# Mask and norm weight by broadcast DMA, a new order of stack fills, and lag 2 in a cross-attention and ternary FFN kernel

## The chip, the cores and the metric

The kernel runs as one program on the 8 cores of one Trainium2 chip. Each core takes 2 of the 16 batches and shares nothing with the others. The metric is the device time in microseconds (us) of the slowest core.

## What is computed

For each batch, x is 128 rows (channels) of 256 columns. One cross-attention block, then one feed-forward block, each with a residual:

```
q = Wq @ layernorm(x) + bq;  k = Wk @ ctx + bk;  v = Wv @ ctx + bv         # 128 x 256 each
dot[h,t,s] = q[h,:,t] . k[h,:,s] / sqrt(8)                                 # 16 heads of 8 rows
mask = m[t] * m[s];  dot = mask*dot - (1-mask)*1e6
x = x + (softmax_s(dot) * mask) @ v
n = layernorm(x);  h = n * rsqrt(mean(n*n) + eps) * w_norm
value, gate = split(bitlinear(h, w_gv));  out = bitlinear(value*silu(gate), w_out)
y = n + out, added to x                                                     # bitlinear: 8-bit rows, ternary weights
```

The ternary weights are made in the kernel: a mean of absolute values over the whole matrix (two totals, one for w_gv, one for w_out), then rounding to -1, 0, 1.

## The kernel before

**Units.** A unit is four heads of one batch; there are 8 (units 0 to 3 are batch 0). A unit has two pairs of heads. `scores(u, pair)` writes the scores with the query on the partitions; VectorE takes their maxima (`maxima`), splits them into two bf16 parts (`split_maxima`), TensorE transposes them (`transpose_maxima`), VectorE copies the result (`evacuate_maxima`), and SyncE loads it by DMA into two rows of the Q stack (`load_maxima`). Only then `scores_transposed(u, pair)` can run: it writes scores minus maximum with the key on the partitions. ScalarE takes the exponentials (`exponential`, 4 a unit), and `values(u, k)` multiplies them by padded values.

**Stacks.** To keep f32 precision with bf16 products, q and k are cut into three bf16 parts (`full`, `rest`, `low`), and products with 0/1 matrices (`places`) put them on 64 rows for each head, together with rows of the mask and of the maximum. Such a stack holds one slot (four heads) of one batch, for q or k: 16 stacks, each filled by 8 products of 256 columns (`fill_stack`), copied out of PSUM by ScalarE (`evacuate_stack`).

**Setting the order.** Each engine has its own queue in the order of the program text, and semaphores between them. TensorE's order is written out by hand up to unit 3's first scores; then a loop over steps n runs `scores(n, 1)`, `scores_transposed(u, .)` and `values(u-1, .)` with u = n - LAG, and `transpose_maxima(n-1)`. Three stacks of batch 1 are filled in the loop's first step. `weight_total(0)` comes in step `TOTALS_STEP`; it needs the absolute sums of the first four weight cuts (`magnitudes`, ScalarE, two cuts after each of units 1 to 3).

**Opening.** The mask and the norm weight come as one row (`vectors`) and are spread over the partitions by TensorE: a product of `ones` with the row (`spread`, L955), copied by ScalarE into `mask_wn`. `keep_warm` issues products without use. The mask's own rows for the stacks are cut into three parts on GpSimd (`cut_mask`) and spread by `spread_mask_rows`.

**After the attention.** VectorE gathers numerators and denominators (`gather(b, .)`), normalises (`normalise(b, .)`); GpSimd rounds the weight cuts (`round_weights`), VectorE clips them (`clip_weights`). Products of the feed-forward block follow.

Lines of the profile: 955 `spread`, 960 `project`, 971 and 972 `project_values`, 977 `keep_warm`, 984 `spread_mask_rows`, 1012 and 1017 `fill_stack`, 1036 `scores`, 1057 `scores_transposed`, 1072 `transpose_maxima`, 1089 `values`, 1099 `weight_total`, 483 `evacuate_stack`, 499 `magnitudes`, 522 `exponential`, 691 `maxima`, 365 and 368 `round_weights`, 725 `clip_weights`, 733 `gather`.

## Time and profile before

| what | value |
|---|---|
| time, median of 3 runs | 100.28 us (100.25 to 100.42) |
| the profiled execution's own time | 100.59 us |
| its span on the slowest core (core 3) | 99.1 us |
| spans of the 8 cores | 96.1 to 99.1 us |
| TensorE busy | 77.5 us, 78% |
| VectorE, ScalarE, GpSimd busy | 63.6, 49.5 and 35.3 us |

The profile is one execution on the slowest core. The span runs from its first to its last instruction; the execution's time has 1.5 us around it. All times of rows are us from the span's start. Products overlap in the array, so a busy TensorE is not TensorE at its peak.

### The profile page before, as it was taken

Reading aid. Unit: us, or ns where it says so; the run is one execution under the profiler, and the core shown is the slowest. Engines: PE = TensorE matmul, PEld = TensorE weight load, DVE = VectorE, ACT = ScalarE, POOL = GpSimd, SP = SyncE. Lnnn points to the kernel's source line nnn. Section 1 sums busy time; section 2 is a strip of 40 time slices with the busy share of each in tenths; the row PEclk is TensorE's granted clock in tenths of the full one; section 3 lists DMA queues with packets and bytes.
Section 4 is the critical chain, followed back from the end, with each engine's and each line's share of the span. In section 5 each row is a group of like instructions: output and inputs, shape, how many; then the busy total and the mean of one; then the engine's idle time right before and its main releaser. Section 6 shows DMA issues by size and latency. Waiting matters only on the chain.

```text
span 99.1 us, 2073 instructions; the slowest of 8 cores (96.1 to 99.1 us)
## 1 busy us (share of the span) xinstructions
PE 77.5 (78%) x583; PEld 43.5 (44%) x583; DVE 63.6 (64%) x150; ACT 49.5 (50%) x93; POOL 35.3 (36%) x57
## 2 busy tenths in 40 slices
PE   4999999999999886973329817999993761899860
PEld 3545366657667663421124202322481340369530
DVE  2908455298064075982048995998599899993930
ACT  0772212444226654979754796768310680690220
POOL 4198572240000000000005994765654685072000
PEclk9999999999999999999755999556999999759999
DMA  1699999100000000000000000000000000000011
GB/s 12 199 176 154 333 301 362 58 7 3 0 0 2 10 1 1 2 2 7 1 0 0 2 4 1 2 7 0 0 3 0 0 0 0 7 3 0 0 53 53
DMA packets 2338, 4.37 MB, mean 44 GB/s; under 512 B 404, under 2 KB 1556, under 8 KB 2328
## 3 DMA queue, kind: packets, MB, share of 16 engines
q1 hardware_dynamic: 2032, 4.03, 14.5%
q10 hardware_dynamic: 296, 0.21, 0.7%
q8 instruction: 5, 0.08, 0.3%
q14 instruction: 5, 0.04, 0.1%
HBM read 3.95 MB, written 0.26 MB: 43 GB/s over the span
## 4 chain that ended last, share of the span: by engine, by line
PE 62%; ACT 13%; issue 12%; DVE 8%; POOL 1%; DVEq 0%; ACTq 0%; POOLq 0%
PE ps L1012 13%; PE ps L977 9%; PE ps L1089 8%; PE ps L1057 6%; ACT w_ternary L499 6%; ACT probs L522 5%; PE ps L1036 4%; PE ps L1017 4%; PE ps L960 4%; PE ps L955 3%; PE ps L1113 3%; PE ps L971 2%; PE ps L972 2%; PE ps L984 1%; DVE hr L803 1%
## 5 line engine op out<-in xcount | busy, mean ns | idle before, releaser
L522 ACT ACTIVATE probs<-ps 128x512 f32<-128x512 f32 x32 | 17.4, 595 | 9.5 <-PE ps L1057 9.2
L691 DVE TENSOR_REDUCE mneg<-ps 128x4 f32<-128x1024 f32 x16 | 19.4, 1217 | 3.8 <-PE ps L1036 3.7
L365 POOL TENSOR_SCALAR w_raw<-w_raw,winv 128x1024 f32<-128x1024 f32 x6 | 6.7, 1118 | 30.6 <-DVE winv L718 30.6
L977 PE MATMUL ps<-ones 128*128 128x256 bf16 x102 | 15.6, 319 | 1.4 <-POOL ones L308 1.4
L977 PEld LDWEIGHTS ps<-ones 128*128 128x128 bf16 x102 | 11.3, 113 | 5.8 <-issue 3.0
L1089 PE MATMUL ps<-probs,vpad 128*32 128x256 f32 x128 | 13.0, 467 | 0.1
L1057 PE MATMUL ps<-qstk,kstk 64*128 64x256 bf16 x64 | 7.6, 322 | 5.6 <-ACT probs L522 5.6
L705 DVE COPY mT<-ps 16x128 bf16<-16x128 bf16 x8 | 1.7, 210 | 9.7 <-PE ps L1072 9.6
L483 ACT ACTIVATE kstk<-ps 128x512 bf16<-128x512 f32 x8 | 4.8, 597 | 6.1 <-PE ps L1017 6.1
L1057 PEld LDWEIGHTS ps<-qstk,kstk 64*128 64x128 bf16 x64 | 2.5, 102 | 10.8 <-issue 10.6
L1036 PE MATMUL ps<-kstk,qstk 64*128 64x256 bf16 x64 | 6.7, 290 | 0.0
L1017 PE MATMUL ps<-m_row,places_of_rows 128*128 128x256 bf16 x32 | 6.6, 291 | 0.0
L483 ACT ACTIVATE qstk<-ps 128x512 bf16<-128x512 f32 x8 | 4.8, 598 | 3.6 <-PE ps L1017 3.6
L499 ACT ACTIVATE w_ternary<-w_raw 128x1024 bf16<-128x1024 f32 x6 | 6.3, 1055 | 0.0
L1089 PEld LDWEIGHTS ps<-probs,vpad 128*32 128x32 f32 x128 | 3.2, 117 | 5.3 <-issue 5.0
L1113 PE MATMUL ps<-w_ternary,hT 128*128 128x512 bf16 x16 | 4.4, 421 | 1.2 <-ACT hT L545 1.2
L368 POOL TENSOR_SCALAR w_ternary<-w_raw 128x1024 bf16<-128x1024 f32 x4 | 4.3, 1076 | 0.6 <-POOL w_raw L365 0.6
L545 ACT ACTIVATE hT<-ps 128x256 bf16<-128x256 bf16 x2 | 0.8, 384 | 6.8 <-PE ps L1108 6.8
L1108 PE MATMUL ps<-identb,hq 128*128 128x128 bf16 x4 | 0.5, 217 | 4.4 <-DVE hq L810 4.4
L711 DVE TENSOR_REDUCE wtotal<-wsum 128x1 f32<-128x4 f32 (+1 forms) x2 | 0.3, 145 | 5.5 <-ACT w_ternary L499 5.5
L630 DVE MEMSET places<- 128x3072 f32 x1 | 2.6, 2618 | 1.8 <-PEq L1235 1.8
L1099 PE MATMUL ps<-wtotal,ones 128*128 128x1 f32 x4 | 1.1, 355 | 3.2 <-DVE wtotal L711 3.2
(144 smaller groups left out, 155.6 us busy)
## 6 DMA issues: line engine op xcount, KB each, us to landing
w_raw<-in_gv SPq DMA_DIRECT2D x4, 512.0 KB, 9.7
w_raw<-in_wo SPq DMA_DIRECT2D x2, 512.0 KB, 10.3
X<-in_x SPq DMA_DIRECT2D x2, 128.0 KB, 3.7
ctxr<-in_context SPq DMA_DIRECT2D x2, 128.0 KB, 3.5
qstk<-mT SPq DMA_DIRECT2D x16, 2.0 KB
y<-hr SPq DMA_DIRECT2D x2, 128.0 KB, 1.9
wqk<-in_wqk ACTq DMA_DIRECT2D x1, 132.0 KB, 2.9
wv<-in_wv SPq DMA_DIRECT2D x1, 64.0 KB, 4.2
```

The costliest lines, as they stand in the source:

```text
L365: rounded = nc.gpsimd.tensor_scalar(w, w, winv[:, n:n + 1], ROUND, ALU.mult, ALU.add)
L483: nc.scalar.activation((kstk if n == "k" else qstk)[:, b, q].rearrange("p i t -> p (i t)"), bank(STACK_BANK[n][b][q]), ACT.Copy).then_inc( ...
L499: nc.scalar.activation(w_ternary[:, c], w_raw[:, c], ACT.Abs, accum_out=wsum[:, c:c + 1]).then_inc(cut_summed, 1)
L522: nc.scalar.activation(probs[:, u % 3, j:j + heads], ps[:, st_bank(h):st_bank(h) + heads], ACT.Exp).then_inc(exp_ready, heads)
L691: nc.vector.tensor_reduce(mneg[:, u, :, pair, :], src.rearrange("p h (k s) -> p h k s", k=TB), AX.X, ALU.max, negate=True).then_inc(max_re ...
L977: nc.tensor.matmul(bank(where, T), ones[:].bitcast(BF16)[:, 0:P], ones[:].bitcast(BF16), start=True, stop=True)
L1012: nc.tensor.matmul(bank(at, T, half * T), places[:, i, a, q, half], part, start=(a == 0 and half == 0), stop=False)
L1017: last = nc.tensor.matmul(bank(at, T, half * T), mask_places[:, i], m_row[:, b * T:(b + 1) * T], start=False, stop=(half == 1))
L1036: last = nc.tensor.matmul(bank(S_BANK + 2 * pair + p, T, k * T), qstk[own, b, q, pair, k * P:(k + 1) * P], kstk[own, b, q, pair, :], start ...
L1057: last = nc.tensor.matmul(bank(st_bank(h + p), T, k * T), kstk[own, b, q, pair, k * P:(k + 1) * P], qstk[own, b, q, pair, :], start=True, ...
L1089: last = nc.tensor.matmul(region(b, q // 2)[32 * j:32 * j + 32], vblocks[:, b, k, q, 32 * j:32 * j + 32], probs[:, u % 3, j, k * T:(k + 1) ...
L1113: last = nc.tensor.matmul(bank(where), hT[:, b, k, :], wgvT[:, k, at:at + HALF], start=(k == 0), stop=(k == KCH - 1))
```

## The change

- `mask_wn` (mask of both batches and norm weight) is loaded by three DMAs that read one row for all 128 partitions. `spread`, its PSUM banks and ScalarE's copies of them are gone; `qmask` is scaled from SBUF. The six products of `WARM_NORM` are gone. The loads on SyncE's queue have a new order.
- The mask rows are cut on VectorE, GpSimd clears the values earlier, and the first batch's K is cut on VectorE. The second batch's moments and normalising move behind the first maxima.
- `fill_stacks` fills several slots at once and alternates between them. The mask's products use one 32-row strip a slot. The first Q stack is copied by VectorE. The order of fills is new: K 0, 1, 2, Q 0, 1, K 3 before the first scores; the four Q stacks of batch 1 are filled in the loop's first three steps.
- The values of both batches lie in one bank; their bias is one product a batch.
- `LAG` is 2. In a step, `transpose_maxima` comes early, `values(u-1, 0)` and the next scores come before `scores_transposed(u, 0)`, and `weight_total(0)` behind the transposition.
- VectorE splits a unit's maxima right behind them and copies the transposed ones one half-unit later.

```diff
-LAG = 3
+LAG = 2
-WARM_START, WARM_NORM, WARM_HIDDEN, WARM_DOWN = 16, 6, (30, 14), (30, 6)
+WARM_START, WARM_HIDDEN, WARM_DOWN = 16, (30, 14), (30, 6)
...
             sp.dma_start(X[:, 0], x[0]).then_inc(ld_x[0], 16)
             sp.dma_start(ctxr[:, 0], ctx_in[0]).then_inc(ld_ctx[0], 16)
+            sp.dma_start(mask_wn[:, 0], across(vectors_in[:, 0:T])).then_inc(ld_mask[0], 16)
+            sp.dma_start(ctxr[:, 1], ctx_in[1]).then_inc(ld_ctx[1], 16)
+            sp.dma_start(X[:, 1], x[1]).then_inc(ld_x[1], 16)
+            sp.dma_start(mask_wn[:, 1], across(vectors_in[:, T:B * T])).then_inc(ld_mask[1], 16)
             sp.dma_start(wv[:], wv_in).then_inc(ld_wv, 16)
-            sp.dma_start(X[:, 1], x[1]).then_inc(ld_x[1], 16)
-            sp.dma_start(ctxr[:, 1], ctx_in[1]).then_inc(ld_ctx[1], 16)
+            sp.dma_start(mask_wn[:, 2], across(vectors_in[:, B * T:(B + 1) * T])).then_inc(ld_wn, 16)
...
             place_query_parts()
             input_root(0)
-            cut_mask()
-            cut_parts("k", 0)
-            input_root(1)
             clear_values()
             cut_parts("k", 1)
+            input_root(1)
             cut_parts("q", 1)
...
             for step in range(3):
                 moments(0, step)
+            cut_mask()
+            normalise_input(0)
             evacuate("k", 0)
-            normalise_input(0)
-            for step in range(3):
-                moments(1, step)
+            cut_rest("k")
+            cut_low("k")
             evacuate("q", 0)
             cut_rest("q")
             cut_low("q")
-            normalise_input(1)
             evacuate("k", 1)
+            evacuate_first_queries()
...
                 maxima(u, 0)
                 if u == 0:
-                    evacuate("q", 1)
-                if u:
-                    split_maxima(u - 1)
+                    for step in range(3):
+                        moments(1, step)
+                if u > 1:
+                    evacuate_maxima(u - 1)
                 if u == TOTALS_STEP:
                     weight_mean(0)
                 maxima(u, 1)
-                if u:
-                    evacuate_maxima(u - 1)
+                split_maxima(u)
+                if u == 0:
+                    normalise_input(1)
+                    evacuate_maxima(0)
+                elif u == 1:
+                    evacuate("q", 1)
...
+            fill_stacks("k", 0, (0, 1))
+            fill_stacks("k", 0, (2,))
+            fill_stacks("q", 0, (0, 1))
+            pe.wait_ge(full_ready["k"], B)
+            fill_stacks("k", 0, (3,))
             scores(0, 0)
             scores(0, 1)
             pe.wait_ge(stack_set, 2)
+            fill_stacks("q", 0, (2, 3))
+            pe.wait_ge(stack_set, 4)
+            pe.wait_ge(ld_wv, 16)
+            pe.wait_ge(ld_bv, 16)
+            project_values(0)
             scores(1, 0)
+            project_values(1)
             scores(1, 1)
+            transpose_maxima(0)
+            pe.wait_ge(stack_set, 7)
+            fill_stacks("k", 1, (0, 1))
             scores(2, 0)
+            pe.wait_ge(xl_ready, B)
             pe.wait_ge(v_padded, TB * B)
+            project("q", 1)
             pe.wait_ge(stack_set, 9)
+            fill_stacks("k", 1, (2, 3))
 
             for n in range(LAG, UNITS + LAG + 1):
                 u = n - LAG
+                if n < UNITS:
+                    scores(n, 1)
+                if n <= UNITS:
+                    transpose_maxima(n - 1)
                 if n == TOTALS_STEP:
                     weight_total(0)
                 if n == UNITS + 1:
                     weight_total(1)
                 if u:
                     values(u - 1, 0)
                 if n < UNITS - 1:
                     scores(n + 1, 0)
                 if u < UNITS:
+                    scores_transposed(u, 0)
+                if u:
+                    values(u - 1, 1)
+                if u < UNITS:
                     scores_transposed(u, 1)
                 if u == 0:
+                    pe.wait_ge(full_ready["q"], B)
+                    fill_stacks("q", 1, (0,))
+                if u < 3:
+                    pe.wait_ge(max_evacuated, u + 2)
+                    fill_stacks("q", 1, (u + 1,))
```

## Rows read from the trace of the kernel before

**Rows 1.** The page: span, and each engine's busy time.
```profile
span 99.1 us, 2073 instructions; the slowest of 8 cores (96.1 to 99.1 us)
PE 77.5 (78%) x583; PEld 43.5 (44%) x583; DVE 63.6 (64%) x150; ACT 49.5 (50%) x93; POOL 35.3 (36%) x57
```

**Rows 2.** The chain that ended last, in time: start, us, what.
```profile
1.42 3.57 PE ps L977 x16
4.99 1.15 PE ps L955 x2
...
7.29 2.00 PE ps L955 x4
...
10.68 1.39 PE ps L984 x3
...
14.07 1.28 PE ps L1012 x6
...
18.82 0.33 PE ps L1036 x4
```

**Rows 3.** Windows: us, PE, PEld, DVE, ACT, POOL busy, granted clock, DMA, GB/s.
```profile
23.00:35.00 12.00, 11.21 (x87) 7.87 (x85) 4.06 (x9) 5.68 (x12) 0.00 (x0) 1.00 0.01 3
...
41.00:62.00 21.00, 12.08 (x137) 4.58 (x135) 13.40 (x28) 15.43 (x31) 7.22 (x8) 0.83 0.01 2
62.00:72.00 10.00, 10.00 (x88) 3.42 (x85) 8.25 (x21) 6.45 (x13) 6.10 (x8) 0.67 0.01 2
```

**Rows 4.** Timeline of ScalarE: start, us, what, [idle before <-releaser].
```profile
35.91 1.09 ACT L522 ACTIVATE probs<-ps 128x512 f32<-128x512 f32 x2 [1.00 <-PE ps L1057]
...
42.92 1.09 ACT L522 ACTIVATE probs<-ps 128x512 f32<-128x512 f32 x2 [0.64 <-PE ps L1057]
...
43.89 1.06 ACT L499 ACTIVATE w_ternary<-w_raw 128x1024 bf16<-128x1024 f32 x1
...
53.05 1.08 ACT L522 ACTIVATE probs<-ps 128x512 f32<-128x512 f32 x2 [2.21 <-PE ps L1057]
...
68.02 2.29 ACT L522 ACTIVATE probs<-ps 128x512 f32<-128x512 f32 x4 [0.19 <-PE ps L1057]
```

**Rows 5.** Timeline of VectorE, GpSimd and TensorE, 52 to 72.
```profile
52.95 1.11 POOL L365 TENSOR_SCALAR w_raw<-w_raw,winv 128x1024 f32<-128x1024 f32 x1 [30.56 <-DVE winv L718]
...
58.67 1.60 DVE L725 TENSOR_SCALAR w_ternary<-w_ternary 128x1024 bf16<-128x1024 bf16 x2
...
60.69 0.43 DVE L725 TENSOR_SCALAR w_ternary<-w_ternary 128x1024 bf16<-128x1024 bf16 x1
...
62.00 0.48 DVE L733 SCALAR_TENSOR_TENSOR den_swapped<-ps,wqk,den 128x256 f32<-128x256 f32 x1 [0.89 <-POOL den L376]
...
70.07 1.00 DVE L785 SCALAR_TENSOR_TENSOR newton<-root,var 128x1 f32<-128x1 f32 x2
...
71.40 3.45 PE L977 MATMUL ps<-ones 128*128 128x256 bf16 x30
71.58 0.48 DVE L733 SCALAR_TENSOR_TENSOR den_swapped<-ps,wqk,den 128x256 f32<-128x256 f32 x1 [0.50 <-PE ps L1089]
```

**Rows 6.** Opening: one tile's DMA landings, then the timeline of VectorE and GpSimd.
```profile
DMA to landing us min/median/max: 2.7/3.7/4.6
```
```profile
6.57 1.03 POOL L339 TENSOR_TENSOR m_rest<-m_full 3x512 f32<-3x512 f32 x1
...
13.87 0.50 POOL L327 MEMSET vpad<- 128x128 f32 x3
13.92 0.42 DVE L667 TENSOR_TENSOR rest_q<-full_q 128x256 f32<-128x256 f32 x1
...
14.79 0.21 DVE L624 SCALAR_TENSOR_TENSOR newton<-root,var_eps 128x1 f32<-128x1 f32 x1
...
15.64 0.41 DVE L650 TENSOR_SCALAR xl<-X,aggr,rstd 128x256 f32<-128x256 f32 x1
```

**Rows 7.** Maxima and products: timeline of VectorE, and the chain at both clocks.
```profile
19.26 1.23 DVE L691 TENSOR_REDUCE mneg<-ps 128x4 f32<-128x1024 f32 x1 [2.81 <-PE ps L1036]
```
```profile
35.59 0.22 PE ps L1057 x4
...
62.15 0.54 PE ps L1057 x4
62.69 1.01 PE ps L1089 x8
```

232 lines of the change are left out of this document (89 added, 143 removed).

## Prediction

> **What bounds the kernel now.** I read the page first (span, shares, chain), then the chain in order of time, windows by stage, and the timeline of each stage on each engine. TensorE is busy 78% of a span of 99.1 us [rows 1]. A share over four stages says little, so I cut the run at its hand-overs.
>
> *Opening, 0 to 18.8.* TensorE is the chain from the first product on: 16 warm products, the mask's spread (1.15), the K projection, the late vectors (2.00), six warm products, the mask rows (1.39), two projections, three stacks, a Q projection, first scores at 18.82 [rows 2]. Sixteen products of 256 columns take 3.57, or 0.22 each, and six fill products 1.28; thirty late ones take 3.45, or 0.115 each [rows 2, 5]. So this core goes through its opening at 1.2 GHz; it reaches 2.4 GHz at 17.3.
>
> *Fill stage, 18.8 to 35.9.* TensorE is busy 11.2 of 12 us at full clock [rows 3]. ScalarE starts its first exponential only at 35.91 [rows 4].
>
> *Attention, 35.9 to 70.3.* Thirty-two exponentials (0.54 apart in a run of four) and six magnitudes (1.04 apart) need 24 of these 34.4 us [rows 4]. The rest is idle, 2.21 of it before 53.05: the weight total stands first in its step on TensorE, waits for the fourth magnitude (which ends at 50.8), and all behind it waits too [rows 4]. From 62 to 72 TensorE is 100% busy at 0.67 of full clock, and the exponentials wait for it [rows 3].
>
> *Hand-over, 62 to 72.* VectorE's gather of batch 0 starts at 62.00, that of batch 1 at 71.58, where it waited 0.50 for the last value product [rows 5]. So two chains arrive nearly together: the attention on TensorE and ScalarE, and batch 0 on VectorE. Behind 71.6 both kernels do the same work.
>
> **The change, part by part.**
>
> *Vectors by DMA.* TensorE loses the spreads (1.15 and 2.00) and six warm products [rows 2], ScalarE two copies. What decides instead: context 1 is issued at 2.44. The X loads landed 2.7 and 4.6 after issue [rows 6], the one further back later; I take 4.6, so 7.0, and K of batch 1 is projected until 8.2 (1.15). VectorE cuts the mask rows from 6.3, when ScalarE's full mask is there. A cut of 256 columns takes 0.42; for 512 I estimate 0.7, bound above by GpSimd's 1.03 [rows 6]: done 7.8 to 8.4. Spreading the rows (1.39) then ends at 9.7. Normalising x takes 1.26 (14.79 to 16.05 for batch 1 [rows 6]), so x is ready at 9.1. Q is projected until 10.9, and fills start there instead of at 14.07: 3.2 earlier. The first mask is needed at 9.1, the other vectors much later. The weights are issued 1.4 later (three more loads) and first read at 43.89 [rows 4]: nothing.
>
> GpSimd now clears the values at 6.6, beside VectorE's cuts. The cut of Q took its 0.42 beside three memsets [rows 6]; beside a GpSimd operation that reads, two tiny VectorE operations took 1.00 [rows 5]. I take nothing; if the long memset (1.83) blocked, up to 1.8 on the opening. The Trainium skill's page SBUF — State Buffer, section "SBUF: two separate sides", says that a VectorE operation with two SBUF inputs is blocked only by a GpSimd operation that reads SBUF; by it the sum stays, and the trace agrees (0.42).
>
> *New fill order.* Six stacks (48 products), not three, stand before the first scores. With 0.215 a product until the clock rises and 0.11 after, and the rise 3.4 to 5.5 behind the start of the fills (here 14.07 to 17.3; I let other cores be later), 16 to 26 products are slow: scores at 17.9 to 18.9. VectorE copies the first Q stack; estimated 0.65, between 0.48 for 256 columns of PSUM and 1.23 for 1024 [rows 5, 7]. I take first scores at 18.3, only 0.5 earlier: the lead is spent on stacks. The mask products on 32-row strips alternate over two slots. Four 64-row products take 0.22 [rows 7], as two 128-row ones do, so a pair of stacks may save 0.2; not counted. The Trainium skill's page TensorEngine Tiling (Array Packing), section "Available Configurations", has four 32-row tiles side by side; with its packing the five paired fills would save about 1.1 at full clock, and no run here shows it.
>
> From 18.3 TensorE issues five score pairs (0.32 each), the other two Q stacks (1.8), the values projections (eight f32 records of 0.21 and two bias products, 2.5), four K stacks of batch 1 (3.6), a Q projection (0.43), and some ten gaps of 0.1: 29.2 with what stands between. VectorE has the maxima (1.23 each [rows 7]), the moments of batch 1 (0.95) and its normalising (1.26) in the same stretch, and frees the scores of unit 2 at 25.7, where TensorE comes at 26.0: close, but no wait. The last two K stacks are copied (0.60 each) before the transposed scores: 30.6, first exponential **31.1**. Against 35.91 that is 4.8 earlier: with lag 2 neither unit 3's scores nor a Q stack of batch 1 stands before it.
>
> *The loop.* Four Q stacks move into it, where three stacks were. I walk ScalarE with 0.54 an exponential, 1.72 a pair (1.09 + 0.64 of waiting), 2.1 for two magnitudes [rows 4] and 0.6 a stack copy. Units 1 to 5 start at 36.9, 42.4, 47.9, 52.8, 57.5; before, 41.20, 45.97, 53.05, 58.10, 61.60. The weight total meets sums that are there since 48, so the 2.21 goes. Two new waits: values(u-1, 0) and the next scores stand before the transposed scores of u, 1.5 of idle a unit on ScalarE once no magnitudes cover it (units 5 to 7); and values(4, 0), which overwrite score banks, wait for the last maxima. Those end at 56.4, while the exponentials of unit 4 end at 55.6. Units 6 and 7 start at 60.8 and 64.1. The last value product follows the last exponential by 1.16 (71.47 against 70.31), so attention ends at 67.5: 4.0 earlier, at 2.4 GHz. At 1.2 GHz from unit 4 on, eight value records take 1.01 instead of 0.5 and transposed scores 0.54 instead of 0.35 [rows 7]: 0.7 a unit and 0.4 at the end, 70.0, so 1.5 earlier.
>
> *VectorE.* The inverse weight scale comes at 51.3 (before, 52.9); three roundings on GpSimd of 2.3 (1.11 and as much again) [rows 5] end at 58.2, the first split at 59.2. VectorE copies the last maxima at 58.5, clips three cuts (0.43 alone, 0.8 beside GpSimd [rows 5]) and starts the gather at 60.4. Before, the same sequence ran from 62.00 to 71.1, 0.5 of it waiting for a root behind the late first region, which now comes early. It is free for batch 1 at 69.0 to 69.3.
>
> What comes last counts: 69.3 against 71.58, a gain of 2.3. The profiled execution took 100.59 (1.5 around its span), 0.31 above the median; 98.3 in its terms, **98.0** as median.
>
> **The rivals.**
>
> *The clock is low from unit 4 on* and TensorE ends the attention at 70 to 70.5: gain 1.1 to 1.5, 99.0. For it: the clock fell to 0.83 on average where TensorE was busy 12 of 21 us [rows 3], and the new loop keeps it about half busy too. Against it: the long idle before 51.3 is gone.
>
> *Both chains are shorter*: the clock holds (67.5), and VectorE meets less GpSimd work (the 1.00 of [rows 5] is one such meeting), gather free at 67.8. Gain 3.8, 96.5.
>
> *The gain is lost*: a low clock adds 1 to 2 in the magnitude units as well, and the wait for the last maxima grows by it: 100.2.
>
> *Slower: the mask load comes late.* One 1 KB row is read for all 128 partitions, and K and Q wait for it. Needed at 9.1, issued at 1.96; what it is later delays the whole run one for one, and it turns the sign at 11.4, 9.4 after issue. The X loads, of the same size, took 4.6 at most [rows 6]. At 12.5 the time is 101.1. No row shows such a load.
>
> That the lag doesn't drop in effect, because the maxima's own load (2 KB) is late for its transposed scores, would need more than the 5 us of a step; I give it nothing.
>
> **How the numbers follow.** Forecast (97.2 to 98.7) 0.48; low clock 0.22; both shorter 0.14; gain lost 0.07; slower 0.09. The range 96.0 to 99.8 leaves 0.16 above and 0.04 below; the likeliest case's own is 97.2 to 98.7. Less than 0.2% can't be told from no change here. Faster 0.84, same 0.05, slower 0.11.
>
> **What would show it.** Right: fills from about 10.9, first scores at 18 to 19, first exponential near 31, no 2 us wait before unit 3's, gathers near 60.4 and 69.3, and as long a way from the second gather to the end as now. Wrong: K's evacuation waiting for its mask; cuts on VectorE far over 0.7; a long stop of TensorE ahead of values(4, 0); exponentials that wait at 1.2 GHz from unit 4 on; a tail made longer by a fall of the clock elsewhere.

## The result: 7% slower, and the profile after

Before and after on one chip: 100.33 us (median of 4 runs) against 107.61 us (106.64 to 107.83). The ratio is 1.074, with a 95% interval of 1.0715 to 1.0766. The forecast was 98.0 with a range of 96.0 to 99.8, so it missed in sign and size. The profiled execution took 106.64 us. An execution counts as slow when the cores of one die run more than 1% longer than the other's at a lower clock, or when it lies more than 1.5% above the fastest of its kernel; ratios with an interval come from the other executions alone, medians and ranges in us from all.

The first view is the span of each core of the changed kernel, with its mean granted clock.

```profile
core 0: 104.8 us, clock 0.802
core 1: 96.3 us, clock 0.945
core 2: 103.3 us, clock 0.851
core 3: 103.2 us, clock 0.769
core 4: 95.7 us, clock 0.925
core 5: 100.3 us, clock 0.864
core 6: 100.8 us, clock 0.828
core 7: 101.1 us, clock 0.828
```

There are two kinds of core. Cores 1 and 4 are as fast as the forecast wanted (98.3 for the profiled execution, so a span of 96.8); the others are 4 to 9 us longer at a lower clock. The time is that of the slowest. Before, all eight lay between 96.1 and 99.1 [rows 1].

Now the slowest core, core 0. This is the chain that ended last, in order of time; it answers to [rows 2].

```profile
2.43 8.06 DMA ctxr<-in_context
...
10.62 1.19 PE ps L965 x2
11.81 1.39 PE ps L985 x3
13.20 1.15 PE ps L965 x2
14.35 2.56 PE ps L1008 x12
...
22.08 0.54 PE ps L1035 x8
```

The chain no longer starts on TensorE but with the load of context 1, which lands 8.06 us after its issue. TensorE waits 4.57 us for it. The fills begin at 14.2, no sooner than before, and the first scores stand at 22.1 where they stood at 18.82: three stacks more are in front of them. On VectorE and ScalarE the mask is late as well, but less:

```profile
10.08 0.42 ACT L454 ACTIVATE qmask<-mask_wn 128x256 f32<-128x256 f32 x1 [3.81 <-DMA mask_wn<-in_vectors]
```
```profile
10.16 0.48 DVE L652 SCALAR_TENSOR_TENSOR full_k<-ps,wqk,mask_wn 128x256 f32<-128x256 f32 x1 [1.04 <-DMA mask_wn<-in_vectors]
```

The loads by tile, core 0, are the reason (least, median and largest time from issue to landing; first the two contexts, then the three broadcast reads). For X before it was 2.7/3.7/4.6 [rows 6].

```profile
DMA to landing us min/median/max: 3.6/5.8/8.1
...
DMA to landing us min/median/max: 7.5/7.9/8.0
```

ScalarE's timeline of the last units on core 0 answers to [rows 4]:

```profile
63.56 1.08 ACT L513 ACTIVATE probs<-ps 128x512 f32<-128x512 f32 x2 [1.63 <-PE ps L1056]
...
68.06 1.09 ACT L513 ACTIVATE probs<-ps 128x512 f32<-128x512 f32 x2 [1.92 <-PE ps L1056]
...
72.56 1.08 ACT L513 ACTIVATE probs<-ps 128x512 f32<-128x512 f32 x2 [1.65 <-PE ps L1056]
```

Units 5, 6 and 7 start at 63.56, 68.06 and 72.56: 4.5 us a unit, where before a unit took 3.3. The same units on core 1:

```profile
58.00 2.07 ACT L513 ACTIVATE probs<-ps 128x512 f32<-128x512 f32 x4 [1.73 <-PE ps L1056]
61.33 2.07 ACT L513 ACTIVATE probs<-ps 128x512 f32<-128x512 f32 x4 [1.26 <-PE ps L1056]
...
64.66 2.07 ACT L513 ACTIVATE probs<-ps 128x512 f32<-128x512 f32 x4 [0.99 <-PE ps L1056]
```

3.33 a unit. The difference is TensorE's clock, and the order in which TensorE now works. Core 0's chain for one unit:

```profile
66.28 1.08 PE ps L1088 x8
67.36 0.54 PE ps L1056 x4
67.90 1.01 PE ps L1088 x8
68.91 0.56 PE ps L1056 x4
...
70.05 0.60 ACT probs L513
...
70.78 1.08 PE ps L1088 x8
```

Values (L1088), transposed scores (L1056), values, transposed scores, then the last exponential, and only then the next values: TensorE's work and the exponentials stand in a row. In windows (us, busy time of TensorE, weight loads, VectorE, ScalarE and GpSimd, granted clock), against [rows 3]:

```profile
41.00:62.00 21.00, 15.53 (x151) 6.07 (x150) 12.51 (x26) 16.25 (x31) 4.41 (x5) 0.84 0.01 2
62.00:72.00 10.00, 7.63 (x63) 2.29 (x63) 7.30 (x19) 4.62 (x9) 6.86 (x9) 0.56 0.01 3
```

In the last window TensorE is busy 76% at 0.56, where before it was busy 100% at 0.67. VectorE's gathers [rows 5] start at 66.50 and 77.58; the second waits for the last value product:

```profile
77.58 0.48 DVE L739 SCALAR_TENSOR_TENSOR den_swapped<-ps,wqk,den 128x256 f32<-128x256 f32 x1 [2.40 <-PE ps L1088]
```

From there to the end it is 27.2 us, as before (27.5). All 6.0 us between 71.58 and 77.58 were lost ahead of it. On core 1 the gathers start at 60.43 and 69.05; the 8.62 us between them are VectorE's own work, so there the second gather waits for no product.

### The profile page after: what moved, and what is told of

It reads as the page before. It is cut to its first block, busy times and chain, and to the rows that moved or that the text cites. A ratio compares the mean times of both kernels' runs of the same rounds, so it can differ in the third digit from the quotient of the medians.

```text
span 104.8 us, 2003 instructions; the slowest of 8 cores (95.7 to 104.8 us)
## 1 busy us (share of the span) xinstructions
PE 79.8 (76%) x567; PEld 39.5 (38%) x567; DVE 64.2 (61%) x155; ACT 48.2 (46%) x90; POOL 32.6 (31%) x53
## 2 busy tenths in 40 slices
DMA packets 2770, 4.76 MB, mean 45 GB/s; under 512 B 452, under 2 KB 1989, under 8 KB 2760
## 4 chain that ended last, share of the span: by engine, by line
PE 52%; issue 17%; ACT 10%; DVE 8%; DMA 8%; SPq 1%; POOL 1%; DVEq 0%; ACTq 0%; POOLq 0%
PE ps L1008 13%; PE ps L1088 11%; DMA ctxr<-in_context 8%; PE ps L1056 7%; ACT probs L513 6%; PE ps L978 3%; PE ps L1015 3%; PE ps L1112 3%; PE ps L1035 3%; PE ps L965 2%; ACT w_ternary L489 2%; PE ps L985 1%; ACT kstk L472 1%; PE ps L971 1%; ACT qstk L472 1%
## 5 line engine op out<-in xcount | busy, mean ns | idle before, releaser
L1088 PE MATMUL ps<-probs,vpad 128*32 128x256 f32 x128 | 16.1, 555 | 3.7 <-ACT probs L513 1.9
L978 PE MATMUL ps<-ones 128*128 128x256 bf16 x96 | 13.9, 311 | 1.4 <-POOL ones L314 1.4
L978 PEld LDWEIGHTS ps<-ones 128*128 128x128 bf16 x96 | 10.6, 112 | 5.4 <-issue 3.2
L1056 PE MATMUL ps<-qstk,kstk 64*128 64x256 bf16 x64 | 8.1, 339 | 4.5 <-ACT probs L513 3.9
L1056 PEld LDWEIGHTS ps<-qstk,kstk 64*128 64x128 bf16 x64 | 2.7, 105 | 12.3 <-issue 12.0
L1112 PE MATMUL ps<-w_ternary,hT 128*128 128x512 bf16 x16 | 6.2, 560 | 1.2 <-ACT hT L536 1.2
L1088 PEld LDWEIGHTS ps<-probs,vpad 128*32 128x32 f32 x128 | 3.8, 129 | 8.4 <-issue 8.0
L472 ACT ACTIVATE qstk<-ps 128x512 bf16<-128x512 f32 x7 | 4.1, 596 | 6.0 <-PE ps L1015 6.0
L965 PE MATMUL ps<-ctxr,wqk 128*128 128x256 f32 x4 | 1.9, 559 | 5.0 <-DMA ctxr<-in_context 5.0
L1015 PE MATMUL ps<-m_row,places_of_rows 32*128 32x256 bf16 x32 | 4.8, 299 | 0.0
L1035 PEld LDWEIGHTS ps<-kstk,qstk 64*128 64x128 bf16 x64 | 2.1, 96 | 4.6 <-issue 4.4
L1008 PE MATMUL ps<-full_k,places 128*128 128x256 bf16 x16 | 3.3, 328 | 0.6 <-ACT kstk L472 0.6
```

The lines of the kernel that those rows point to most:

```text
L472: nc.scalar.activation((kstk if n == "k" else qstk)[:, b, q].rearrange("p i t -> p (i t)"), bank(STACK_BANK[n][b][q]), ACT.Copy).then_inc( ...
L978: nc.tensor.matmul(bank(where, T), ones[:].bitcast(BF16)[:, 0:P], ones[:].bitcast(BF16), start=True, stop=True)
L1008: nc.tensor.matmul(bank(STACK_BANK[n][b][q], T, half * T), places[:, i, a, q, half], part, start=(a == 0 and half == 0), stop=False)
L1015: last = nc.tensor.matmul(bank(STACK_BANK[n][b][q], T, half * T), mask_places[own, i], m_row[own, b * T:(b + 1) * T], start=False, stop=(h ...
L1035: last = nc.tensor.matmul(bank(S_BANK + 2 * pair + p, T, k * T), qstk[own, b, q, pair, k * P:(k + 1) * P], kstk[own, b, q, pair, :], start ...
L1056: last = nc.tensor.matmul(bank(st_bank(h + p), T, k * T), kstk[own, b, q, pair, k * P:(k + 1) * P], qstk[own, b, q, pair, :], start=True, ...
```

## The experiments

Fifteen kernels ran, in the order in which they stand here. The kernel before ran beside each of them and took 100.4 us as median each time (98.7 to 100.7). Most had four executions, so a median is good to about the range given with it.

### One edit at a time: the loads, and the order of the loop

**Full rows.** The masks and the norm weight come from an array of 128 equal rows.

```diff
-            sp.dma_start(mask_wn[:, 0], across(vectors_in[:, 0:T])).then_inc(ld_mask[0], 16)
+            sp.dma_start(mask_wn[:, 0], wide_in[:, 0:T]).then_inc(ld_mask[0], 16)
```

> The changed kernel, but the two mask rows and the norm weight are read from an array of 128 equal rows, laid out in DRAM ahead of the launch, by three ordinary loads of 128 x 1 KB at the same places of SyncE's queue, instead of three reads of one row that repeat it 128 times. Theory A (the broadcast read is what is slow, because many descriptors go to one DRAM row): the masks and context 1 land by 5.5 us after the span's start on all cores, as context 1 did before the change, the fills of the stacks start at about 11 us on every core, the first exponential stands at 31 us on all eight instead of on four, and the run is 2 to 3 us shorter than the changed kernel, about 104.5 to 105.5. Rival (384 KB more on the queue are slow whatever their address): landings and time as in the changed kernel, 107 to 108. If the loss sits in the attention loop alone, even an opening that is 3 us shorter leaves the run above the 100.3 of the kernel before.

Measured: 103.83 us (102.32 to 105.27), 3.8 less than the change. The number of packets (2770) and the bytes (4.76 MB) are the same, the landings are not. Largest time from issue to landing on the eight cores: contexts 4.1 to 5.3 us (in the change, with the broadcast reads, 5.1 to 8.3), the mask and weight rows 4.8 to 5.4 (5.2 to 10.7). Fills start at 9.8 to 10.7 on all cores. So theory A holds in that the read of one row is what is slow; that this comes from many descriptors on one DRAM row isn't shown. The gain is larger than its 2 to 3 us, and something else keeps the time above that before.

**Transposed scores first.** The order inside a step of the loop as before the change; all else as changed.

```diff
+                if u < UNITS:
+                    scores_transposed(u, 0)
                 if u:
                     values(u - 1, 0)
                 if n < UNITS - 1:
                     scores(n + 1, 0)
                 if u < UNITS:
-                    scores_transposed(u, 0)
+                    scores_transposed(u, 1)
                 if u:
                     values(u - 1, 1)
-                if u < UNITS:
-                    scores_transposed(u, 1)
```

> The changed kernel, but with the attention loop's order inside a step as it was before the change: transposed scores (u, 0) ahead of values (u-1, 0) and the next unit's scores, and transposed scores (u, 1) ahead of values (u-1, 1). Lag 2, fills and loads stay as changed. Theory B (the loss is in the loop: the values wait for all exponentials of the unit before, and the transposed scores stand behind them, so exponentials, values and transposed scores run one after the other, the four banks of the last units are not used, and TensorE idles at 1.2 GHz): a unit of the second sequence takes 3.2 us again and not 4.5 where the clock is 0.5, the slowest core's gather(1) comes 3 to 5 us sooner and the run takes 102 to 104 us. Rival C (the loop's order is worth nothing; what makes the second half slow is the lower clock itself, come from idle time elsewhere, or lag 2): 106.5 to 108, with 4.5 us a unit still. Rival D (the opening alone): as C.

Measured: 103.09 us (ratio to before 1.026, 1.019 to 1.033), 4.5 less than the change. The last units of the slowest core:

```profile
62.32 1.08 ACT L513 ACTIVATE probs<-ps 128x512 f32<-128x512 f32 x2 [0.93 <-PE ps L1056]
...
66.64 2.06 ACT L513 ACTIVATE probs<-ps 128x512 f32<-128x512 f32 x4 [0.60 <-PE ps L1056]
```

Unit 5 now takes 4.3 us and unit 6 takes 2.8, since transposed scores go to the next two of four banks while exponentials still run. That is theory B, with less than it promised: the second gather of the slowest core comes at 75.89 instead of 77.58, and another 1.4 us are won behind it (25.8 us to the end instead of 27.2). Gather (0) isn't sooner for it: units 1 and 2 take 6.0 us, where the changed order took 5.4 at a high clock. The second gather now follows the first by 8.6 to 8.8 us on every core, which is VectorE's work.

**Both edits.**

> Both edits together: full rows of mask and norm weight by ordinary loads, and transposed scores ahead of the values in each step. If theories A and B are both right and add up, 99 to 101 us: opening as forecast (fills at 11, first exponential at 31), loop as before the change, and what is left of the forecast of 98.0. If B alone is right, no better than the run with the order alone. If neither, 107.

Measured: 100.75 us (99.82 to 100.98, ratio 1.0013, 0.998 to 1.005): level with the kernel before. Together they give 6.9 of the 8.3 that they give singly, and the forecast's 98.0 is still 2.7 away. The edit is the two diffs above.

**The other side: the kernel before with the new order only**, lag 3, its fills and loads kept.

```diff
-                if u < UNITS:
-                    scores_transposed(u, 0)
                 if u == 0:
+                    scores_transposed(u, 0)
...
                     scores(n + 1, 0)
+                if 0 < u < UNITS:
+                    scores_transposed(u, 0)
+                if u:
+                    values(u - 1, 1)
                 if u < UNITS:
                     scores_transposed(u, 1)
...
-                if u:
-                    values(u - 1, 1)
```

> The kernel before, lag 3, its fills and loads as they were; only the order inside a step of the attention loop is that of the change for the units after the first: values (u-1, 0) and the next scores ahead of transposed scores (u, 0), values (u-1, 1) ahead of transposed scores (u, 1). Theory B: slower than the kernel before by 3 to 5 us, 103.5 to 105.5, with units of 4 to 4.5 us in the second sequence where the clock is 0.5. Rival C: 100 to 101, since lag, opening and the transposition's place are as before.

Measured: 107.64 us (ratio 1.071, 1.068 to 1.073), more than theory B gave. So the order alone, put into the kernel before, costs all that the change costs. The slowest core, last units:

```profile
65.90 1.08 ACT L522 ACTIVATE probs<-ps 128x512 f32<-128x512 f32 x2 [1.75 <-PE ps L1057]
...
70.40 1.08 ACT L522 ACTIVATE probs<-ps 128x512 f32<-128x512 f32 x2 [1.92 <-PE ps L1057]
```

4.5 a unit again, with the same 1.9 of waiting. Before the loop nothing differs, so neither the opening nor the lag is needed for it. That the sum is the same 7.3 us is in part chance, and not all of it is the clock. On this core, 5, unit 0 takes 6.60 us instead of 5.29 at a granted clock of 1.00 from 33 to 41 us, and unit 2 takes 8.72 instead of 7.08: between the first weight total, for which TensorE waits until 52.55, and unit 3's transposed scores now stand unit 2's first values and the next scores, at a clock of 0.50. These 2.9 us come ahead of the last units.

### Where the rest of the forecast went

**Filler products in the opening**, on top of both edits.

```diff
             project("k", 0)
+            keep_warm(10, 5)
             pe.wait_ge(ld_ctx[1], 16)
             project("k", 1)
+            keep_warm(4, 5)
             spread_mask_rows()
+            keep_warm(2, 5)
```

> The run with both edits (full rows, transposed scores first; 100.75 us), and 16 products of ones in the opening in three places (10 behind the projection of context 0, 4 behind that of context 1, 2 behind the mask rows), written to a stack bank that is not yet in use. Theory E (the change dropped TensorE's filler products, TensorE idled 3 to 4 of the 5 us from 5 to 10, the clock fell to 1.2 GHz and the first fills run at half speed until 13 to 18 us): granted clock 1.0 from 9 to 18 us on all cores, first scores at 17.0 where they stood at 16.9 to 19.7, and 1.5 to 2.8 us off the slowest core: 98.0 to 99.3. Rival F (the clock of the opening is set by something else, or what is gained there is lost before the first exponential): 100.5 to 101.

Measured: 100.78 us (99.49 to 100.9), no shorter. That is the rival's number. Yet the opening did what theory E said: first scores at 15.4 to 16.1 on all eight cores (before this edit 16.9 to 19.7), first exponentials at 28.1 to 28.7. Seven cores have spans of 93.8 to 96.2. The eighth has 99.1, and its windows show where (us, busy TensorE, granted clock):

```profile
26.00:28.00 2.00, 1.15 (x16) 1.00 0.00 0
28.00:30.00 2.00, 0.90 (x13) 1.00 0.05 14
30.00:32.00 2.00, 2.00 (x11) 0.51 0.00 0
```

The clock falls at 30 us, and units 0 to 2 take 7.1, 7.5 and 7.3 us. In the 5 us before the fall TensorE never waited longer than 1.10 us. On core 2 the same stretch has the same busy time, no fall, and units of 5.4, 6.0 and 5.9:

```profile
26.00:28.00 2.00, 1.15 (x17) 1.00 0.00 0
28.00:30.00 2.00, 0.90 (x12) 1.00 0.06 14
30.00:32.00 2.00, 2.00 (x19) 1.00 0.00 0
```

What is gained ahead of the loop is lost on the core where the clock falls first and longest, and the time is that core's. Cores 3 and 4 fall there too and come back sooner (spans of 95.3 and 96.2), and every core has low stretches later, from 41 to 56 us a mean of 0.54 to 0.85.

**Fills of the second batch's query stacks ahead of values (u-1, 1)**, on top of both edits.

```diff
-                if u:
-                    values(u - 1, 1)
                 if u == 0:
...
                     fill_stacks("q", 1, (u + 1,))
+                if u:
+                    values(u - 1, 1)
```

> The run with both edits, and in steps u = 0, 1, 2 the fills of the query stacks of the second sequence ahead of values (u-1, 1) instead of behind them. Theory G (in the run with both edits ScalarE waits 0.58 us for each of these fills behind the exponentials, and the magnitudes and the next exponentials stand behind that copy; with the change's own order of values the fills came 0.6 sooner): units 2 and 3 take 5.4 us instead of 6.0, and the run is 1.0 to 1.7 us shorter, 99.0 to 99.8. Rival: hidden elsewhere (VectorE's maxima set the pace there), 100.5 to 101.

Measured: 100.22 us (98.08 to 100.9), between the two ranges. On cores 2, 5, 6 and 7 units 1 and 2 take 5.4 us instead of 6.0 as theory G says, and these cores have spans of 93.6 to 94.5. The other four went at 1.2 GHz for part of the loop and took 97.4 to 98.5. Twelve executions took 98.08 to 100.9, those of both edits 99.82 to 100.98: the gain isn't clear of their spread.

**The order turned back for units 5 to 7 only**, full rows.

```diff
+                if 5 <= u < UNITS:
+                    scores_transposed(u, 0)
                 if u:
                     values(u - 1, 0)
                 if n < UNITS - 1:
                     scores(n + 1, 0)
-                if u < UNITS:
+                if u < 5:
                     scores_transposed(u, 0)
+                elif u < UNITS:
+                    scores_transposed(u, 1)
                 if u:
                     values(u - 1, 1)
-                if u < UNITS:
+                if u < 5:
                     scores_transposed(u, 1)
```

> The changed kernel with full rows (103.8 us) and the order inside a step turned back only for units 5 to 7, where no magnitudes stand between the exponentials. Theory B, sharper: the changed order costs only in units without magnitudes on ScalarE, since there ScalarE has nothing to do while TensorE runs values; in units 1 to 4 it is free or even 0.6 us a unit better. So units 6 and 7 take 2.8 to 3.2 us instead of 4.5, and the run takes 99 to 100.5, no worse than with the order turned back everywhere (100.75). If the order costs in every unit: 101.5 to 103.

Measured: 102.32 us (ratio 1.015, 1.008 to 1.022). Units 5 and 6 are short (2.1 to 3.6 us) on every core. As a median this is worth 1.5 of the 3.1 us that the order in every step gives on top of full rows, though the executions overlap (101.27 to 102.76 here, 102.32 to 105.27 with full rows alone). The two longest cores (99.4 and 99.5) lost theirs in units 0 to 2, 5.8 to 9.0 us each, at a mean clock of 0.54 and 0.71 from 33 to 56 us. The sharper theory missed: in the magnitude units the changed order is free only while the clock is high.

**Lag 3**, on top of both edits and the early fills.

```diff
-LAG = 2
+LAG = 3
...
             fill_stacks("k", 1, (2, 3))
+            scores(2, 1)
+            transpose_maxima(1)
+            pe.wait_ge(full_ready["q"], B)
+            fill_stacks("q", 1, (0,))
+            scores(3, 0)
+            pe.wait_ge(max_evacuated, 2)
+            fill_stacks("q", 1, (1,))
```

> The run with both edits and the early fills, and lag 3 instead of 2: scores (2, 1), the transposition of maxima 1, the fills of query stacks 4 and 5 and scores (3, 0) stand ahead of the loop, the copies of those stacks ahead of the first exponential. Theory H (with lag 2 values (4, 0) wait 1.0 to 1.6 us for the last maxima, and each unit's transposed scores have little slack to its maxima's way through SyncE's queue): no wait of values for VectorE's maxima, first exponential 1 us later for the work moved ahead of it, later units faster; net 0 to 1.5 us shorter than the run with early fills, 98 to 99.5. Rival (lag 2 costs nothing and the later start of the exponentials does): 100 to 101.5.

Measured: 101.51 us (ratio 1.014, 1.007 to 1.020), the rival's number. First exponentials stand at 32.1 to 35.1, where lag 2 has 29.6 to 30.7, and the loop gives back only part. So lag 2 was a good part of the change: the medians of this run and of that with the early fills are 1.3 us apart (101.29 to 102.45 against 98.08 to 100.9).

### Holding the clock

**Fillers in the loop too**, on top of both edits, the early fills and the opening's fillers.

```diff
+            keep_warm(5, 6)
             project("q", 1)
...
+                if u == 0:
+                    pe.wait_ge(full_ready["q"], B)
+                    keep_warm(7 + 2 * pair, 6)
+                elif pair and u < LAST_UNITS:
+                    pe.wait_ge(max_ready, 2 * (u + LAG) + 2)
+                    keep_warm(8, 2)
```

> Full rows, transposed scores first, early fills and the 16 opening products, and filler products inside the loop where TensorE was seen waiting with high clock: 5 ahead of the last projection of queries, 7 and 9 ahead of the transposed scores of unit 0, 8 ahead of transposed scores (u, 1) of units 1 to 4. In the run with the opening products alone seven cores had spans of 93.8 to 96.2 us and one, whose clock fell at 30 us and stayed at 1.2 GHz for 11 us, 99.1; it had been busy 1.15 and 0.90 us of the two stretches of 2 us before the fall. Theory E2 (what is left of the forecast is lost to the clock between 30 and 56 us, on whichever core it falls): clock 1.0 from 9 to 48 us on all cores, units 1 to 3 at 5.4 us on all, spans of 93.5 to 95.5 and a time of 96 to 97.5 us, below the kernel before. Rival (the clock falls there whatever TensorE does, or the products delay the chain by as much): 99.5 to 100.8.

Measured: **95.25 us** (94.6 to 95.83); the ratio to the kernel before is 0.9475 (0.944 to 0.951). It is 0.75 under the range of theory E2, and the fastest version, 12.4 us under the change and 5.2 under the kernel before. All spans lie between 92.3 and 93.8. Windows of its slowest core, 6 (us, busy TensorE, clock):

```profile
9.00:18.00 9.00, 9.00 (x78) 1.00 0.98 293
33.00:50.00 17.00, 15.03 (x158) 1.00 0.01 2
50.00:62.00 12.00, 9.29 (x96) 0.86 0.01 3
```

The one fall left in the loop costs that core about 1.2 us: at 50.92 eight fillers run at half speed, and its first gather comes 31.0 us after its first exponential, 29.8 on the other seven.

```profile
45.54 1.03 PE L978 MATMUL ps<-ones 128*128 128x256 bf16 x8 [0.23 <-DVE mneg L697]
...
50.92 1.86 PE L978 MATMUL ps<-ones 128*128 128x256 bf16 x8 [0.66 <-DVE mneg L697]
```

Not all of the 5.2 us are won in front of the second gather. Behind it every core of this version takes 25.8 or 25.9 us, every core of the kernel before 27.3 to 27.5, though no edit touches that work. Here are the last 30 filler products that stand together there, before (core 3) and in this version (core 2):

```profile
86.77 4.56 PE L977 MATMUL ps<-ones 128*128 128x256 bf16 x30
```
```profile
81.08 3.44 PE L978 MATMUL ps<-ones 128*128 128x256 bf16 x30
```

They run in part at 1.2 GHz before, and so do the eight products ahead of them (2.48 us against 1.89). That makes 1.5 of the 5.2 us; which of the edits keeps the clock high there isn't shown.

**The changed order, full rows and fillers** (with 10 more in each of the last three steps).

```diff
+                if u >= TOTALS_STEP:
+                    keep_warm(10)
                 nc.tensor.transpose(bank(MISC, P // 2)[0:2 * STRIPS * TB].bitcast(BF16),
```

> The changed order of the loop kept (values and next scores ahead of the transposed scores), full rows, the opening products and the same filler products in the loop, and 10 more in each of the last three steps ahead of the transposition or the weight total. Against 103.8 us for full rows alone. Theory: the order costs 4.5 us a unit at 1.2 GHz against 3.3 at 2.4 GHz, since values of 1.08 and transposed scores of 0.61 us stand one behind the other between two exponentials; with the clock held high its units 5 to 7 take 3.3 us on all cores and the time is 97 to 98.5 us, so the order is harmful only through the clock. Rival (the order costs by itself, or the clock can't be held in units without magnitudes): clock 0.5 from 58 to 70 us on several cores, 4.5 us a unit, 100.5 to 103.

Measured: 97.4 us (ratio 0.970, 0.968 to 0.972), 6.4 less than full rows without fillers. All eight cores show 1.00 from 9 to 66 us, and units 6 and 7 start 3.3 us apart on each. So at 2.4 GHz the changed order costs at most 2.2 us (97.4 against 95.25, which also has the early fills), and not 4.5: in the changed kernel the order is harmful mostly through the clock. Even these 2.2 look like the cost of the ten added fillers more than of the order. From first exponential to second gather this run takes 39.9 us on every core; the change itself, without fillers, took 38.0 on its cores 1 and 4, where the clock was 0.92 from 41 to 62 us and 1.00 behind, and the early fills with transposed scores first 38.2 on core 2.

**The broadcast reads by themselves**, in the kernel before, into a tile that nothing reads; and the control with full rows.

```diff
+            def more(k):
+                v = vectors_in[:, k * T:(k + 1) * T].broadcast_to([P, T])
+                sp.dma_start(spare[:, k], v).then_inc(ld_spare, 16)
...
+            more(0)
             sp.dma_start(ctxr[:, 1], ctx_in[1]).then_inc(ld_ctx[1], 16)
+            sp.dma_start(X[:, 1], x[1]).then_inc(ld_x[1], 16)
+            more(1)
+            sp.dma_start(wv[:], wv_in).then_inc(ld_wv, 16)
+            more(2)
```

> The kernel before, and beside all it does three reads of one row of 1 KB repeated on 128 partitions, at the places of SyncE's queue that the change gives them (and contexts, inputs and value weights in the change's order), to a tile that nothing reads; the output waits for them too. The disputed cost by itself. Theory A: contexts and inputs that landed at most 6.0 us after issue before now land up to 8 us after it, the loads on ScalarE's queue (the vector of masks, the mask rows) too, first exponentials come 1 to 3 us later than 35.9 on the worst core, 101.5 to 103.5 us. Rival (the broadcast reads only delay those who wait for them): 100.3 to 100.8.

> The control to the run before it: the same three loads of 128 x 1 KB into the unused tile from 128 different rows. Theory A: contexts and inputs land up to 5 us after issue, 0 to 0.7 us slower than the kernel before, 100.3 to 101. Rival (the amount moved is what costs): the same as with the broadcast reads.

Measured: 100.38 us (ratio 1.0006, 0.9986 to 1.0026) and 100.31 us (0.993, 0.982 to 1.003): neither costs anything there, against theory A's 1 to 3 us. The second interval is wide because it rests on two executions, of which one took 98.7, as the kernel before also does now and then. The landings are slow all the same. Context 1 takes 4.8 to 8.0 us with the broadcast reads and 4.5 to 5.4 with full rows. On core 6, contexts:

```profile
DMA to landing us min/median/max: 3.5/5.8/8.0
```

So it lands at about 10.5, and the kernel before projects it only then:

```profile
11.28 1.06 PE L970 MATMUL ps<-ctxr,wqk 128*128 128x256 f32 x2
```

TensorE doesn't stop for it. The late landing is the same in both kernels. It costs only where the change has taken away the work that covered it.

**The change itself plus the fillers**, broadcast reads and order kept; the diffs are those of the three groups of fillers above.

> The changed kernel itself, broadcast reads and loop order included, with the same filler products as the run with the changed order, full rows and fillers (97.4 us) and nothing else. It tells how much of the 7.3 us that the change lost is the clock, and what the broadcast reads cost once the clock is held. If the clock is nearly all of it: units as in that run (6.3, 5.4, 5.4, 4.8, 5.9, 3.3, 3.3 us), the opening later by what context 1 and the mask land later (0 to 3 us on the worst core), 98 to 100.5 us, below the kernel before or level with it. If broadcast reads and order cost by themselves as much as their single removals gave (3.8 and 4.5): 103 to 106.

Measured: 101.9 us (99.85 to 102.42), between the two ranges that were given. By medians the fillers are thus worth 5.7 of the change's time, and the broadcast reads 4.5 beside fillers (101.9 against 97.4). The four executions spread by 2.6 us, so this split is rough: by the shortest of them it would be 7.8 and 2.5. The loop's windows show 1.00 on all cores from 33 to 66 us, and first exponential to second gather is 39.9 on all eight. The spread sits in the opening: fills start at 9.9 on core 0 and at 14.7 on core 4 (span 100.5), where TensorE stops for context 1:

```profile
10.61 0.67 PE L965 MATMUL ps<-ctxr,wqk 128*128 128x256 f32 x2 [4.16 <-DMA ctxr<-in_context]
```

The clock isn't held there. After this stop core 4 has a granted clock of 0.50 from 12 to 18 us, and fills to first scores take 7.25 us, on core 0 5.74. So the late load costs twice: by the wait, and by 1.5 us of low clock behind it.

**The kernel before plus fillers.**

```diff
+                if u and pair and u < LAST_UNITS:
+                    pe.wait_ge(max_ready, 2 * (u + LAG) + 2)
+                    keep_warm(8, 2)
...
-                pe.wait_ge(sums_ready, n + 1)
                 pe.wait_ge(max_evacuated, UNITS if n else TOTALS_STEP - 1)
+                keep_warm(10 if n else 20)
+                pe.wait_ge(sums_ready, n + 1)
```

> The kernel before with filler products: 12 instead of 6 in the opening, 8 ahead of transposed scores (u, 1) of units 1 to 4, 20 ahead of the first weight total's wait and 10 ahead of the second's. If the kernel before loses to the clock as the change did, its low stretches (0.5 to 0.85 from 33 to 66 us) go and it takes 98 to 99.5. If it is bound by work in a row (the opening at full speed up to 35.9 us, magnitudes, the 2.2 us behind the weight total), it stays at 99.8 to 100.5, and the 95.25 us of the version with both edits and fillers are then the change's own gain, which a held clock lets through.

Measured: 101.45 us (101.2 to 101.62), 1.0 slower than before and above both ranges. Six more products in the opening take 1.28 us there and start the fills at 15.14 instead of 13.86. The loop, at a clock of 1.00 on six cores from 33 to 66 us, is no shorter: from the first exponential to the shuffle in gather (1) 36.6 us on core 3, and 36.3 before. So these fillers alone don't give the 95.25 us. That the kernel before is bound by work in a row, as the expectation had it, isn't shown by this: unit 2 is 0.7 us shorter and unit 6 0.9, but units 1 and 3 are 0.7 and 1.3 longer, so the fillers took what the clock gave. Fewer of them, or elsewhere, in the opening too, weren't tried.

**The first broadcast read behind context 1 and input 1** in SyncE's queue; the change plus fillers otherwise.

```diff
-            sp.dma_start(mask_wn[:, 0], across(vectors_in[:, 0:T])).then_inc(ld_mask[0], 16)
             sp.dma_start(ctxr[:, 1], ctx_in[1]).then_inc(ld_ctx[1], 16)
             sp.dma_start(X[:, 1], x[1]).then_inc(ld_x[1], 16)
+            sp.dma_start(mask_wn[:, 0], across(vectors_in[:, 0:T])).then_inc(ld_mask[0], 16)
```

> The change plus the filler products (101.9 us), with the first broadcast read moved behind context 1 and input 1 in SyncE's queue; the three broadcast reads themselves stay. In the run without that move context 1 landed 5.0 to 8.0 us after its issue and its projection waited 1.9 us on one core and 4.2 on another. If the order in the queue is what delays context 1: it lands 4 to 5.5 us after its issue on every core, fills start at 9.7 to 11 where the mask is not later than that, and the time is 98 to 99.5. Rival (broadcast reads slow every transfer in flight, on both queues, wherever they stand, or the mask is then the late one): 101 to 102.5.

Measured: 100.09 us (98.91 to 102.62) against 101.9 (99.85 to 102.42), so the times can't be told apart, and 100.09 lies between the two ranges that were given. The landings can: context 1 lands 3.5 to 5.5 us after issue on every core, and TensorE waits 1.1 for it on the slowest core. But the broadcast reads still take up to 9.8 us, and there K's evacuation waits for its mask:

```profile
11.26 0.48 DVE L652 SCALAR_TENSOR_TENSOR full_k<-ps,wqk,mask_wn 128x256 f32<-128x256 f32 x1 [2.24 <-DMA mask_wn<-in_vectors]
```

The queue's order moves part of the delay from one tile to the other. Of what was tried only full rows remove it. Why a repeated read of one row is slow, and why by a different amount from core to core and run to run, stays open.

## Why the prediction was wrong

**Loads.** The step "I take 4.6, so 7.0" for context 1 failed: it landed at 10.5 on the slowest core (8.1 after issue), because the broadcast read in front of it is slow itself and slows what runs beside it (with full rows 5.3 after issue at most, in the first such run). The rival on the mask had the right mechanism and priced the wrong tile: it asked for a mask 9.4 after issue to turn the sign, and got one at 8.0, while context 1, which stands ahead of the mask rows on TensorE, came 3.5 us later than I took and put off the fills by 3.3 (14.15 instead of 10.9). I had written that no row shows such a load, and still gave it 9 in 100.

**Opening.** Fills to first scores was forecast at 7.4 and took 7.9 on core 0. The first exponential came 12.6 after the first scores (forecast 12.8). From the landing on, the walk of the opening came out in its sum. On cores 1 and 4, where context 1 landed 5.4 and 6.0 after issue, the first exponential stands at 31.05 and 30.4 (forecast 31.1). VectorE's cut of the mask rows took 0.68 (estimate 0.7) beside a memset of 1.83, and its copy of the first Q stack 0.69 (0.65). The change also dropped filler products (1.28) and the spreads, and I counted them as pure gain. With full rows the first exponential stands at 29.6 to 32.5 on the eight cores, with fillers as well at 28.1 to 28.7, so they carried the opening's clock. The mask products on 32-row strips gave nothing in sum: four for a pair of stacks take 0.32 at 2.4 GHz, where four took 0.44 before, but two for a single stack also take 0.32, where two took 0.22. The rule of the Trainium skill's page TensorEngine Tiling (Array Packing), section "Available Configurations", with which I had set 1.1 us beside the sum, does not show as a gain here.

**Loop.** On core 1 units 1 to 7 start at 37.4, 42.8, 48.1, 53.0, 58.0, 61.3 and 64.7, within 0.6 of the forecast. Gathers at 60.4 and 69.05 hit 60.4 and 69.3. The step that failed is the price of the low clock, "0.7 a unit". It is 1.2 in units without magnitudes (4.5 against 3.3) and 1.5 in units with them (core 3 of the change: 6.9 against 5.4). I had added the longer products of one half of a unit, values and transposed scores. That is right for one: 1.55 us on core 0 (66.28 to 67.83) against 0.89 on core 1 (60.21 to 61.10). But a unit has two such halves, and in this order both stand in the row between two pairs of exponentials, so twice 0.66 counts. The order also leaves TensorE busy only about three quarters of the time, and it stayed at 1.2 GHz from 64 us to the attention's end on cores 0 and 3. I gave this rival 22 in 100 and 99.0 us; a low clock in these units is seen on six of eight cores. On core 0 the loop, from first exponential to second gather, took 42.9 us instead of the 38.2 forecast; with the first exponential 3.6 late this is the whole of the 8.3 us by which the second gather missed.

**Slowest of eight.** I walked one core, and took the case in which the clock holds as the likeliest. The time is the maximum of eight. The core I walked had been the slowest before, with its opening at 1.2 GHz; the fills started at 10.6 to 13.9 on the eight cores then, and at 10.7 to 14.4 after, so the lead of 3.2 us that I gave the new opening was the best core against the worst. On cores 1 and 3 TensorE did the same work between 28 and 32 us; core 3's clock fell and core 1's did not. Here are both, core 1 first:

```profile
30.00:32.00 2.00, 0.44 (x6) 1.00 0.00 1
32.00:34.00 2.00, 1.71 (x15) 1.00 0.02 5
```
```profile
30.00:32.00 2.00, 0.46 (x6) 1.00 0.00 1
32.00:34.00 2.00, 1.70 (x10) 0.52 0.02 5
```

The Trainium skill's page TensorE: Matmul & The Clock Gate, section "What's actually happening", puts it that "the default state is throttled, and activity releases the throttle". The fillers agree: 103.83 to 97.4 us with no other edit. Why the clock falls on one core and not on another with the same work stays open.

**What held.** The weight total's wait of 2.21 is gone, values (4, 0) wait for the last maxima (1.59 on core 0; 1.05 to 1.27 in two experiments), lag 2 brings the first exponential forward, and on the slowest core the tail is as long as before. A gain exists once loads, order and clock are mended, 95.25, but it isn't the forecast's 2.3 us alone: 1.5 of the 5.2 come from the clock behind the second gather, where I had taken both kernels as equal, and the fillers were no part of the change.

The account of the 12.4 us between 107.61 and 95.25, in one order of removal: fillers 5.7 (net of what they cost themselves), broadcast reads 4.5, order and place of the fills and the ten added fillers of the last steps 2.2. Taken singly without fillers, the reads gave 3.8 and the order 4.5, so the terms are not independent, and each is good to 1 or 2 us.

## What to carry to other kernels

Work taken off an engine's queue may have been the cover of a late load, or what held that engine's clock; ask for each before counting it as gain. Where a loop lets an engine idle, price it at the low clock on the worst core, and count every product between two dependent steps, not the average. A load form that no row shows (here one row repeated over 128 partitions) should be measured before anything waits for it; laying the copies out in DRAM was the cheap cure.

## What the runs showed of the hardware

- Three reads of a 1 KB row repeated over 128 partitions land 3.7 to 10.8 us after issue in the five kernels that have them, against 3.3 to 6.5 in the nine with the same bytes in the same number of packets from different rows. Loads beside them suffer, on ScalarE's queue too: the 64 KB of mask places took up to 8.3 us, and 4.7 at most in the first run with full rows. With the first such read issued behind context 1 and input 1 they took 5.5 at most.
- The granted clock in the rows can stay at 1.00 while products run at half speed. Core 1 of the change shows 1.00 from 9 to 18 us, and until 14 us its fills are 0.21 apart:

```profile
11.48 1.06 PE L1008 MATMUL ps<-full_k,places 128*128 128x256 bf16 x4
```

With the opening's fillers the same four products are 0.11 apart:

```profile
9.78 0.62 PE L1011 MATMUL ps<-full_k,places 128*128 128x256 bf16 x4
```

So the spacing of products is the surer sign of the two.
- With equal work and equal idle time, the fall of the clock comes on some cores and not on others, and it came where TensorE hadn't waited longer than 1.33 us at a time in the 5 us before (core 3 of the change, at 32 us; 1.10 on core 5 of the run with the opening's fillers). A few fillers (8 a unit, 1.03 us) in the idle time ended it in the loop on seven of eight cores. They delayed the chain by little: first exponential to second gather takes 38.4 to 38.5 us on these seven, and 38.2 on core 2 of the run with early fills and no fillers.
